# Two stacked recurrences: the second layer's last eight steps by halves, in the first layer's accumulators

**Trace summary.** How to read it: one execution, slowest core, us unless ns; L and a number is a source line. 1 busy time by engine, 2 the same in 40 slices (tenths; PEclk the granted TensorE clock), 3 DMA queues, 4 the chain that set the end, 5 groups by cost and what they waited for, 6 DMA issues and landing times.

```text
span 373.6 us, 23120 instructions; the slowest of 8 cores (367.9 to 374.0 us)
## 1 busy us (share of the span) xinstructions
PE 323.5 (87%) x9947; PEld 310.5 (83%) x9947; DVE 255.7 (68%) x1231; ACT 248.2 (66%) x1178; POOL 134.4 (36%) x350
## 2 busy tenths in 40 slices
PE   0105657899999999999999999999999999999873
PEld 0002545799999999999999999999999999999873
DVE  0297657777777777777777777777777777666521
ACT  4652525577777777777777777777777777776621
POOL 3532027333333333333333333333333333333210
PEclk9999665699999999999999999999999999996665
DMA  7993000000000000000000000000000000000000
GB/s 155 294 329 126 1 2 3 4 5 31 6 31 8 27 10 27 9 25 14 25 12 24 15 21 18 12 23 11 28 10 29 9 29 6 33 4 31 5 32 28
DMA packets 5298, 14.10 MB, mean 38 GB/s; under 512 B 838, under 2 KB 1094, under 8 KB 5196
## 3 DMA queue, kind: packets, MB, share of 16 engines
q1 hardware_dynamic: 4896, 12.59, 10.8%
q10 hardware_dynamic: 300, 0.05, 0.1%
HBM read 8.44 MB, written 4.19 MB: 34 GB/s over the span
## 4 chain that ended last, share of the span: by engine, by line
PE 80%; DVE 9%; DMA 4%; ACT 3%; issue 2%; SPq 1%; ACTq 0%; POOLq 0%; POOL 0%; DVEq 0%
PE acc L301 27%; PE acc L291 26%; PE acc L274 16%; PE acc L276 8%; DMA x_in<-x 4%; PE acc L271 3%; DVE x_peak_parts L545 2%; ACT h L469 1%; DVE z L627 1%; PE gate L237 1%; DVE arg L640 1%; SPq L218 1%; DVE h_parts L648 1%; DVE w_lo_rec L588 1%; DVE w_lo_in L588 1%
## 5 line engine op out<-in xcount | busy, mean ns | idle before, releaser
L291 PE MATMUL acc<-h_parts,w_lo_rec 128*128 128x16 f16 x4096 | 160.2, 170 | 10.0 <-ACT h_parts L474 5.3
L301 PE MATMUL acc<-h_parts,w_hi_rec 128*128 128x32 f16 x4096 | 155.9, 178 | 0.3
L627 DVE TENSOR_REDUCE z<-acc 128x64 f32<-128x128 f32 (+1 forms) x381 | 93.3, 246 | 83.3 <-PE acc L301 62.4
L291 PEld LDWEIGHTS acc<-h_parts,w_lo_rec 128*128 128x128 f16 x4096 | 136.0, 97 | 14.4 <-ACT h_parts L474 7.3
L301 PEld LDWEIGHTS acc<-h_parts,w_hi_rec 128*128 128x128 f16 x4096 | 130.2, 97 | 0.8 <-DVE h_parts L648 0.2
L274 PE MATMUL acc<-x_parts,w_hi_in 128*128 128x128 f16 (+1 forms) x768 | 124.0, 248 | 0.0
L276 PE MATMUL acc<-x_parts,w_lo_in 128*128 128x64 f16 (+1 forms) x768 | 113.6, 210 | 0.0
L758 POOL TENSOR_TENSOR x_leaked<-h,leak 128x64 f32<-128x64 f32 x127 | 43.5, 343 | 180.6 <-DVE h_parts L648 180.5
L274 PEld LDWEIGHTS acc<-x_parts,w_hi_in 128*128 128x128 f16 x768 | 73.6, 102 | 3.0
L276 PEld LDWEIGHTS acc<-x_parts,w_lo_in 128*128 128x128 f16 x768 | 73.5, 102 | 0.0
L463 ACT ACTIVATE gate<-z 128x32 f32<-128x32 f32 x256 | 51.0, 201 | 33.5 <-DVE z L627 14.4
(11 more groups left out here) (89 smaller groups left out, 164.7 us busy)
## 6 DMA issues: line engine op xcount, KB each, us to landing
out<-outs SPq DMA_DIRECT2D x15, 256.0 KB, 2.2
x_in<-x SPq DMA_DIRECT2D x7, 512.0 KB, 15.7
w_rec<-wh SPq DMA_DIRECT2D x4, 512.0 KB, 15.2
w_in<-wz SPq DMA_DIRECT2D x2, 512.0 KB, 6.1
w_in<-wx SPq DMA_DIRECT2D x2, 512.0 KB, 12.2
x_in<-x SPq DMA_DIRECT2D x2, 256.0 KB, 19.5
out<-outs SPq DMA_DIRECT2D x1, 192.0 KB, 1.9
b_rows<-b ACTq DMA_DIRECT2D x6, 2.0 KB
```

The source lines that it names most:

```text
L291: mm = nc.tensor.matmul(acc[:, 0, at, :], w_lo[layer][W_REC][:, k, g * P:(g + 1) * P], h_parts[layer][:, k, 0, :], start=first and step == ...
L301: mm = nc.tensor.matmul(acc[:, :, at, :], w_hi[layer][W_REC][:, k, g * P:(g + 1) * P], h_parts[layer][:, k, :, :], start=False, stop=k == ...
L627: nc.vector.tensor_reduce(z[layer][:, of(ks), :], acc(chunk), AXIS.X, ALU.add).then_inc(z_made[layer], 1)
```

**Timings so far.**

| | before |
|---|---|
| time, median of 3 runs | 373.82 us (373.66 to 373.99) |
| the profiled execution: its time, span of its slowest core (7) | 375.98 us, 374.0 us |
| spans of all cores | 367.9 to 374.0 us |
| TensorE busy, of the span | 323.5 us (87%) |
| VectorE, ScalarE, GpSimd busy | 68%, 66%, 36% |
| granted clock of core 7, 350 to 355, 355 to 360, 360 to 374 us | 0.57, 0.77, 0.50 |
| start of two slots after each other, full clock (330.46 to 332.80 us) | 2.34 us |
| the same at half clock, 0.60 in the stretch (339.98 to 343.07 us) | 3.09 us |

**Reference program.**

```python
h_new = tanh(h * (1 - alpha) + sigmoid(h @ Wh.T + z_t @ Wz.T + b) * z_t)   # layer 0, 128 steps, z = x
x = x + hs0
next_h = tanh(x_t @ Wx + b1 + prev_h @ Wh1)                                # layer 1, 128 steps
x = x + hs1
```

**Modification.** From step `ALONE` = T - LAG = 120 on, the second layer's product, sum, tanh and rounding go by halves, in the order that the first layer has. The chunks of these steps (30 and 31) use the banks `acc0`, whose last use by the first layer is waited for. The counts of the semaphores follow (`nth`, `nth_state`). Steps before 120 stay as they are.

```diff
+    ALONE = T - LAG
+    def pieces(layer, step):
+        return HALVES if layer == 0 or step >= ALONE else (range(K),)
...
-                if layer == 0:
-                    return acc0[g // 2][chunk % 2][:, :, g % 2], g % 2 == 0
+                if layer == 0 or chunk * CHUNK[1] >= ALONE:
+                    return acc0[g // 2][chunk % 2][:, :, g % 2, :CHUNK[layer]], g % 2 == 0
                 return acc1[chunk % 2][:, :, g], g == 0
...
-            def first_product(t):
+            def product_by_halves(layer, t):
+                last = len(pieces(layer, t - 1)) - 1
+                pe.wait_ge(hi_made[layer], nth_state(layer, t - 1, 0))
+                product_lo(layer, t, range(K), HALVES[0])
+                pe.wait_ge(hi_made[layer], nth_state(layer, t - 1, last))
+                product_lo(layer, t, HALVES[0], HALVES[1])
+                pe.wait_ge(lo_made[layer], nth_state(layer, t - 1, 0))
+                product_hi(layer, t, HALVES[0], HALVES[0])
+                pe.wait_ge(lo_made[layer], nth_state(layer, t - 1, last))
+                product_hi(layer, t, HALVES[0], HALVES[1]).then_inc(rec_done[layer], 1)
+                product_lo(layer, t, HALVES[1], HALVES[1])
+                product_hi(layer, t, HALVES[1], HALVES[0])
+                product_hi(layer, t, HALVES[1], HALVES[1]).then_inc(rec_done[layer], 1)
...
+                        if c * CHUNK[1] >= ALONE and g == 0:
+                            pe.wait_ge(z_made[0], nth(0, (T - CHUNK[0] if c % 2 == 0 else T) - 1))
...
+                    if u >= ALONE:
+                        product_by_halves(1, u)
+                    else:
...
-                    act.wait_ge(z_made[1], u + 1)
-                    nc.scalar.activation(h[1][:, u % 4], z[1][:, :, :], ACT.Tanh,
-                                         scale=unscale[1]).then_inc(h_made[1], 1)
+                    for n, ks in enumerate(pieces(1, u)):
+                        act.wait_ge(z_made[1], nth(1, u, n))
+                        nc.scalar.activation(h[1][:, u % 4, of(ks)], z[1][:, of(ks), :], ACT.Tanh,
+                                             scale=unscale[1]).then_inc(h_made[1], 1)
                     if u < T - 1:
-                        act.wait_ge(h_made[1], u + 1)
-                        nc.scalar.activation(h_parts[1][:, :, 0, :], h[1][:, u % 4], ACT.Copy,
-                                             scale=STATE).then_inc(hi_made[1], 1)
+                        for n, ks in enumerate(pieces(1, u)):
+                            act.wait_ge(h_made[1], nth(1, u, n))
+                            nc.scalar.activation(h_parts[1][:, of(ks), 0, :], h[1][:, u % 4, of(ks)], ACT.Copy,
+                                                 scale=STATE).then_inc(hi_made[1], 1)
...
             def sum_parts(layer, step):
-                for n, ks in enumerate(PIECES[layer]):
+                for n, ks in enumerate(pieces(layer, step)):
                     def acc(chunk):
-                        sums_of = acc1[chunk % 2] if layer else acc0[n][chunk % 2]
+                        sums_of = acc0[n][chunk % 2] if len(pieces(layer, step)) > 1 else acc1[chunk % 2]
```

More of the change, by code:

```diff
@@ L55, in cond_recurrences @@
     HALVES = (range(K // 2), range(K // 2, K))
-    PIECES = (HALVES, (range(K),))
     X_ENDS = [*range(0, T, 16), T - 8, T]
+    ALONE = T - LAG
+    def pieces(layer, step):
+        return HALVES if layer == 0 or step >= ALONE else (range(K),)
     def nth(layer, step, piece=None):
-        pieces = len(PIECES[layer])
-        return (step + 1) * pieces if piece is None else step * pieces + piece + 1
+        earlier = 2 * step if layer == 0 else step + max(0, step - ALONE)
+        return earlier + (len(pieces(layer, step)) if piece is None else piece + 1)
     def nth_state(layer, step, piece=None):
-        return nth(layer, step + 1, piece)
+        if step < 0:
+            return len(pieces(layer, step)) if piece is None else piece + 1
+        return len(pieces(layer, -1)) + nth(layer, step, piece)
     def of(blocks):
@@ L357, in _ @@
                 if t is not None:
-                    first_product(t)
+                    product_by_halves(0, t)
                 input_products(lots[0])
@@ L362, in _ @@
                         pe.wait_ge(w_lo_made[1][W_REC], W_PIECES)
[L363 to L366, removed]
+                    if u >= ALONE:
+                        product_by_halves(1, u)
+                    else:
+                        pe.wait_ge(hi_made[1], nth_state(1, u - 1))
+                        product_lo(1, u, range(K), range(K))
+                        pe.wait_ge(lo_made[1], nth_state(1, u - 1))
+                        product_hi(1, u, range(K), range(K)).then_inc(rec_done[1], 1)
                 input_products(lots[1])
@@ L602, in first_state @@
             def first_state(layer):
-                for ks in PIECES[layer]:
+                for ks in pieces(layer, -1):
                     nc.vector.tensor_scalar(h_parts[layer][:, of(ks), 0, :], h_init[:, of(ks), :],
                                             early[FIRST][:, COND:COND + 1], None, ALU.mult).then_inc(hi_made[layer], 1)
-                for n, ks in enumerate(PIECES[layer]):
+                for n, ks in enumerate(pieces(layer, -1)):
                     dve.wait_ge(hi_made[layer], nth_state(layer, -1, n))
@@ L798, in _ @@
                 if u is not None and u % 2:
-                    pool.wait_ge(h_made[1], u + 1)
+                    pool.wait_ge(h_made[1], nth(1, u))
                     pool.wait_ge(x1_made, (u + 1) // 2)
```

**Predicted.** The second layer's last eight steps were taken as one dependent loop, 2.00 us a step, 0.95 beside the matmuls. 373.8 - 1.65 gave 372.2; 372.3 us was predicted for possible added gaps, 8 times in 10 between 371.7 and 373.1.

**Outcome.** The edit saved 0.57% of the run time.

| | before | after |
|---|---|---|
| time, median of 12 runs each | 374.08 us | 372.26 us |
| ratio of the two | | 0.9943 (0.9921 to 0.9964) |
| profiled execution: slowest core, its span | core 7, 374.0 us | core 3, 369.8 us |
| start of product 120 on that core | 355.32 us | 352.63 us |
| tail of that core | 16.24 us | 14.71 us |

The account below looks back on a forecast made before the run.

Parts of the forecast that it names:

- the 1.65 us that were forecast: Second layer's last eight steps: 1.50 us from five free transitions, 0.05 before step 122, 0.10 from the last sum and tanh.
- A free step: Five of seven transitions in the second layer's last eight steps: 0.65 us behind the matmuls for 0.95, saving 0.30 each.
- The first half's rounding ends 0.13 us after the second tanh: In each halved step: half sum about 0.25, half tanh 0.22, rounding end about 0.13 later, with gaps 0.65 us.
- Before step 122 0.05 us, before step 123 nothing: Two transitions not free: TensorE waits for DVE's cut input pieces, gaining 0.05 us; then input products keep it busy, gaining nothing.
- The input products find their banks free: Last two chunks' input products go to first-layer banks that are free by then, so they don't wait; no separate size.
- The last sum and tanh give 0.10: At the end of the second layer's last step, the last sum and tanh save 0.10 us more.
- The other side: TensorE, resting less, falls to half clock earlier or longer: three more slot pairs 374.4 us, four 375.2; chance of slower 0.04.

**Why the prediction was right.**

The prediction was 372.3 us, and 372.26 us were measured. That the two lie 0.04 us apart is luck: the kernel before was put at 373.8 us and measured 374.08, so the forecast saving of 1.5 us stands against 1.8 by the medians and 2.1 by the ratio. The main cause is shown: when the second layer runs alone, each step is a closed loop, and the change lets the operations on the first half run under those on the second. At full clock a step fell from 1.93 to 1.66 us, and the tail of eight steps from 16.22 to 14.61 us, 1.61 of the 1.65 us that were forecast. With the first half's signal held back to the end of the product the tail came back to 15.87 us; with the rounding whole again, to 15.86. Either alone loses about 1.25 of the 1.61 us, of which some 0.2 and 0.3 us are gaps behind waits on ScalarE that the changed kernel hides or doesn't have, and not lost overlap. What is left still adds up to more than the gain. A pair of halves also lasts longer than the whole instruction (two sums 0.36 us against 0.30, two tanhs 0.36 against 0.27), which only the overlap pays back; no kernel left out both parts, so how they combine is open.

The prediction got the mechanism right, and its 1.65 us in the tail came out as 1.61 partly by luck. On the two cores of the changed kernel whose clock stayed at half from step 122 on the tail was 14.78 us, against 16.20 to 16.24 on the six such cores of before: 1.44 us at equal clock. The other 0.17 came from a clock that was back at full for a step or two on the other six cores, which the prediction had no term for.

- *A free step, one that waits for nothing but the loop itself, gains 0.30 us, 0.65 in place of 0.95 behind the matmuls.* A little large at equal clock. In the changed kernel 0.69 us lie between the last matmul (363.31) and the next product (364.00): sum 0.24, tanh 0.23, rounding 0.13, gaps 0.09. The three instructions add up to the 0.60 that was forecast; the gaps were put at 0.05. At equal clock the gain was 0.27, at full clock (1.93 to 1.66) and at half (2.00 to 1.73). The clock made up for part of this: in some of the last steps it was back at full, as here on core 3, and such a step gained 0.33 against the 2.00 of before. So step 123>124 and the three behind it gained 0.27 to 0.33 each.

The clock by stretch of the kernel after, core 3; the columns are busy time of PE, PEld, DVE, ACT and POOL with their instructions, granted clock, DMA share, GB/s:

```profile
355.00:360.00 5.00, 4.33 (x108) 4.25 (x105) 2.07 (x11) 1.51 (x9) 0.45 (x1) 0.50 0.01 5
360.00:368.00 8.00, 4.63 (x136) 4.01 (x134) 3.34 (x17) 3.25 (x18) 1.36 (x3) 0.71 0.07 27
```

The slowest core of before had 0.50 from 360 us to its end. It isn't shown that the change brought the clock back. Between products 123 and 127 it was at full for a step or two on six cores of the changed kernel, on two of the kernel before (0 and 6), and on four with whole steps in the first layer's banks.

- *The first half's rounding ends 0.13 us after the second tanh.* Right: 0.13. The prediction gave no reason for the figure, and the reason isn't that half the columns take half the time. With the rounding alone by halves, the half took 0.24 us against 0.26 and the tail fell only to 15.91 us. In the page of the changed kernel a rounding of 32 columns takes 222 ns on average, and in that of before one of 64 takes 257 (second figure behind the bar): most of such an instruction doesn't depend on the columns. It ends 0.13 us behind the second tanh because it starts 0.09 to 0.10 us before that tanh ends. The Trainium skill, "VectorE: DVE Perf Modes", section "The TRN2 errata — SBUF-src ops pay a fixed extra latency per instruction", states a fixed extra cost for each instruction on VectorE or ScalarE that reads SBUF; the traces agree, as the second 32 columns add 35 ns to 222.

```profile
L487 ACT ACTIVATE h_parts<-h 128x32 f16<-128x32 f32 x254 | 45.1, 222 | 0.0
L488 ACT ACTIVATE h_parts<-h 128x64 f16<-128x64 f32 x127 | 32.6, 257 | 4.0
```

- *Before step 122 0.05 us, before step 123 nothing.* 121>122 went from 2.32 to 2.30 and 122>123 from 2.24 to 2.23. Most of the 0.05 was missed here. The shorter sum came, but the wait on TensorE that the change adds for the first layer's sums, long done by then, took it back: from the end of the cut to the first input product passed 0.14 us in place of 0.05, and with the banks and that wait alone this step grew from 2.32 to 2.36 us.
- *The input products find their banks free, so they don't wait.* The banks were free, but the wait instruction that guards them cost the 0.09 us just told. With whole steps in the first layer's banks the tail was 16.2 us, so the banks pay nothing themselves. The halves use them so that VectorE doesn't read a bank that TensorE writes; the overlap without them was not tried. The Trainium skill, "PSUM — Partial Sum Buffer", section "PSUM bank collisions raise a hardware error", says that two engines may not use one bank and quadrant at once; no run here shows it.
- *The last sum and tanh give 0.10.* Right: 1.74 became 1.64.
- *The other side, a clock that falls earlier, at 0.75 us for a pair of slots.* It did not come: at half clock the halved steps still gained 0.27 us. Its price didn't fit the tail either. 3.09 against 2.34 us is the length of one slot, not of a pair, and of a slot that TensorE fills with the work of both layers (its granted clock was 0.50 from 339.98 to 343.07 us); the steps of the tail, which mostly wait, cost 2.00 against 1.93 us before and 1.73 against 1.66 after.

What the tail doesn't explain, 2.1 less 1.6 us in the ratio, stays open. It lies within the interval. With whole steps in the first layer's banks the time was 0.21% less although the tail of the profiled execution stood still, so a ratio here can be off by some tenths of a per cent for reasons that the tail doesn't show.

**What to carry to other kernels.**

In a chain of short dependent instructions, cutting the work in two doesn't shorten an instruction much (0.24 against 0.26 us for half of the columns); it pays where each engine gets its second piece while its first is already on the way, from the product to the start of the next product without a break. One link left whole, a signal or a rounding, cost about three quarters of the gain (1.25 of 1.61 us), gaps behind waits included. Where a change moves the end by 1.6 us of 374, read the stretch it acts on, core by core; the total alone could not have told these variants from each other.

**What the runs showed of the hardware.**

- Instructions on ScalarE and VectorE overlap their successors when nothing makes them wait: two half sums took 0.36 us together and one took 0.24; two half tanhs 0.36, where one takes 0.23.
- The place of a wait that is long fulfilled can cost. With ScalarE's wait for the output addition ahead of that for the sum, the gap before a whole tanh was 0.10 in place of 0.02 us, and the step 2.00 in place of 1.93. All even steps of the four kernels with this order have the gap, on all cores; their odd steps, which lack that wait, and all steps of the three kernels with the other order have 0.03. In the changed kernel the first half's tanh has the gap too, but it is hidden, as the second half's tanh waits for its own sum. That the order is the cause was read from the traces and not tested by itself.
- The same on TensorE: with a long fulfilled wait added ahead of an input product, 0.14 us passed before it where 0.05 stood without.
- The cores of one execution are scattered long before the tail. Product 120 began between 349.33 and 355.32 us on the eight cores of the kernel before, and the tanh of step 31 already between 141.80 and 146.60. The last three cores were 3, 4 and 7, whose granted clock was 0.83 in the first 80 us, against 0.85 to 0.87 on the others. The clock between 340 and 350 us doesn't order them: it was 0.66 on cores 2 and 5, the first to begin product 120, and 0.83 on core 4, one of the last. What scatters them isn't shown.
